# Three blocks of features an expert instead of four, in the gated experts of an image tower

## The edit

The block of the last 64 gate features and the one of the last 64 up features become one block of 128: its rows 0 to 63 are up features, its rows 64 to 127 gate features. An expert has three blocks (gate 0 to 127, up 0 to 127, the shared one) in three banks; experts alternate between two sets of three banks. The splits write the parts of the weights in the new order of columns, with two instructions in place of each one. The loads, their order and the down product stay as they are.

```diff
@@ gated_experts
-                self._gated_up(self.unit(), 0, [0, HALF], D, 2 * (e % 2), HALF)
+                self._packed_up(self.unit(), e)
@@
+def packed_banks(c, e):
+
+    return [c.bank[i] for i in ((0, 1, 2), (3, 6, 7))[e % 2]]
@@ class TensorSide
+    def _packed_up(self, w, e):
+        c = self.c
+        self.whole()
+        self.pe.wait_ge(self.sem["hid_ready"], self.at("hid_ready", -2 if e else 0))
+        if e == 1:
+            self.pe.wait_ge(self.sem["gap_ready"], self.at("gap_ready"))
+        for i, bank in enumerate(packed_banks(c, e)):
+            m = self.wide(bank[:, :], w, slice(i * P, i * P + P))
+            if i:
+                m.then_inc(self.sem["gu_ready"], 1)
@@ class ScalarSide
+    def _packed_up(self, w, e):
+        c = self.c
+        gate, _, rest = packed_banks(c, e)
+        for i, (bank, rows) in enumerate(((gate, slice(0, P)), (rest, slice(HALF, P)))):
+            self.act.wait_ge(self.sem["gu_ready"], self.at("gu_ready", i + 1))
+            self.act.wait_ge(self.sem["hid_ready"], self.at("hid_ready", i - 1))
+            self.act.activation(c.hid[rows, 1, i, :], bank[rows, :], ACT.Silu).then_inc(self.sem["silu_ready"], 1)
@@ class VectorSide
+    def _packed_up(self, w, e):
+        c, v, at = self.c, self.dve, 2 * (e % 2)
+        _, up, rest = packed_banks(c, e)
+        self.dve.wait_ge(self.sem["down_ready"], self.at("down_ready"))
+        for i, (bank, rows, to) in enumerate(((up, slice(0, P), slice(0, P)), (rest, slice(0, HALF), slice(HALF, P)))):
+            self.dve.wait_ge(self.sem["silu_ready"], self.at("silu_ready", i + 1))
+            v.tensor_tensor(c.hid[to, 0, at + i, :], c.hid[to, 1, i, :], bank[rows, :], ALU.mult).then_inc(
+                self.sem["hid_ready"], 1)
@@ class PoolSide
+    def _packed_up(self, *a):
+        self.split_late("silu_ready", 1)
@@ split
-        self.pool.tensor_scalar(hi, raw, 1.0, 1.0, ALU.mult, ALU.mult).then_inc(self.sem["half_split"], 1)
+        for a, h, _ in self.blocks(u, raw, hi, lo):
+            m = self.pool.tensor_scalar(h, a, 1.0, 1.0, ALU.mult, ALU.mult)
+        m.then_inc(self.sem["half_split"], 1)
         self.pool.wait_ge(self.sem["half_split"], u + 1)
-        self.pool.tensor_tensor(lo, raw, hi, ALU.subtract).then_inc(self.sem["split_ready"], 1)
+        for a, h, l in self.blocks(u, raw, hi, lo):
+            m = self.pool.tensor_tensor(l, a, h, ALU.subtract)
+        m.then_inc(self.sem["split_ready"], 1)
+
+    def blocks(self, u, raw, hi, lo):
+
+        if not UNITS[u][0].startswith("L2m"):
+            return [(raw, hi, lo)]
+        a = raw.rearrange("p (c w n) -> p c w n", c=2, w=2)
+        both = [x.rearrange("p (c n) -> p c n", c=2) for x in (hi, lo)]
+        first = [x[:, :, 0:2 * P].rearrange("p c (w n) -> p c w n", w=2) for x in both]
+        last = [x[:, :, 2 * P:].rearrange("p c (w n) -> p c w n", w=2) for x in both]
+        return [(a[:, :, :, 0:P], *first), (a[:, :, ::-1, P:], *last)]
```

More of the change, by code:

```diff
@@ L658, in _gated_up, with _packed_up @@
     def _gated_up(self, *a): pass
+    def _packed_up(self, *a): pass
     def _clear_repeats(self): pass
```

## What the kernel has to compute

```python
E, H, D = 8, 192, 192
g = jax.nn.silu(jnp.einsum('bsd,edh->bseh', x, w_gate))
u = jnp.einsum('bsd,edh->bseh', x, w_up)
expert_out = jnp.einsum('bseh,ehd->bsed', g * u, w_down)
routed = jnp.einsum('bse,bsed->bsd', dense_g, expert_out)
...
return alpha * shared + (1.0 - alpha) * routed
```

## The kernel as it stood

| what | value |
|---|---|
| median of 3 runs | 1206.3 us |
| lowest and highest run | 1201.87 and 1209.54 us |
| profiled execution, its own time | 1199.06 us |
| its span | 1197.3 us |
| PE busy | 1099.1 us (92%) |
| DVE busy | 540.1 us (45%) |
| ACT busy | 436.3 us (36%) |
| POOL busy | 461.0 us (39%) |
| chain that ended last: PE, DVE, ACT | 78%, 12%, 4% |

### Profiler output for the unedited kernel

How to read it: one execution, slowest core, us unless ns; L and a number is a source line. 1 busy time by engine, 2 the same in 40 slices (tenths; PEclk the granted TensorE clock), 3 DMA queues, 4 the chain that set the end, 5 groups by cost and what they waited for, 6 DMA issues and landing times.

```text
span 1197.3 us, 17962 instructions
## 1 busy us (share of the span) xinstructions
PE 1099.1 (92%) x6724; PEld 909.0 (76%) x6724; DVE 540.1 (45%) x1746; ACT 436.3 (36%) x1097; POOL 461.0 (39%) x497
## 2 busy tenths in 40 slices
PE   7799998899899999999989989999877999988898
PEld 5566886677787889997678678999556788766788
DVE  7253637676546320024644642000775443475431
ACT  1232317557157232215824822221322211165321
POOL 6220606465455333335534633332322324254420
PEclk8698999999999999999999989999998999999989
DMA  5201430020200212332010011222200013201110
GB/s 180 104 1 55 131 129 28 1 99 2 93 1 2 71 69 93 146 119 73 2 61 33 2 47 65 96 96 74 95 1 21 20 59 123 93 1 44 51 47 14
DMA packets 20592, 72.98 MB, mean 61 GB/s; under 512 B 2414, under 2 KB 8174, under 8 KB 20250
## 3 DMA queue, kind: packets, MB, share of 16 engines
q1 hardware_dynamic: 19352, 67.42, 16.1%
q10 hardware_dynamic: 578, 4.20, 0.9%
q0 software_dynamic: 576, 0.22, 0.1%
HBM read 71.41 MB, written 0.42 MB: 60 GB/s over the span
## 4 chain that ended last, share of the span: by engine, by line
PE 78%; DVE 12%; ACT 4%; issue 3%; POOL 2%; DMA 0%; DVEq 0%; POOLq 0%; ACTq 0%
PE bank L712 70%; PE bank L1005 5%; DVE xs L1628 1%; DVE stats L1558 1%; ACT prob L1396 1%; POOL parts L1994 1%; ACT xs L1327 1%; PE bank L822 1%; DVE probT L1898 1%; ACT probT L1257 1%; POOL rstd L2005 1%; PE bank L825 1%; DVE ve L1567 1%; DVE mv L1561 1%; PE bank L824 1%
## 5 line engine op out<-in xcount | busy, mean ns | idle before, releaser
L712 PE MATMUL bank<-xs,parts 128*128 128x512 f32 (+1 forms) x1800 | 376.5, 363 | 32.1 <-DVE xs L1628 8.2
L712 PEld LDWEIGHTS bank<-xs,parts 128*128 128x128 f32 x1800 | 297.9, 192 | 95.3 <-issue 20.4
L712 PE MATMUL bank<-wts,hid 128*128 128x192 f32 (+1 forms) x1584 | 265.9, 328 | 1.2 <-ACT hid L1366 0.8
L712 PEld LDWEIGHTS bank<-wts,hid 128*128 128x128 f32 x1584 | 260.4, 191 | 5.7 <-issue 1.1
L1992 POOL TENSOR_SCALAR parts<-raw 128x1536 fp32r<-128x1536 f32 (+5 forms) x60 | 79.0, 1316 | 351.8 <-PE bank L712 125.1
L1994 POOL TENSOR_TENSOR parts<-raw,parts 128x1536 fp32r<-128x1536 f32 (+5 forms) x60 | 181.3, 3022 | 5.0
L2015 POOL TENSOR_SCALAR prob<-prob,rden 128x256 f32<-128x256 f32 x288 | 132.5, 481 | 76.0 <-DVE rden L1679 76.0
L1375 ACT ACTIVATE hid<-bank 128x512 f32<-128x512 f32 x120 | 70.5, 599 | 175.9 <-PE bank L712 175.4
L2005 POOL TENSOR_TENSOR rstd<-ve,neghalfs 128x2 f32<-128x2 f32 x40 | 28.1, 703 | 226.0 <-DVE ve L1567 102.4
L1718 DVE SCALAR_TENSOR_TENSOR x<-bank,cw,x 128x192 f32<-128x192 f32 x64 | 23.7, 412 | 179.9 <-PE bank L712 179.8
L712 PE MATMUL bank<-hid 64*128 64x256 f32 (+2 forms) x592 | 83.4, 401 | 3.6 <-ACT prob L1396 3.0
(11 more groups left out here) (250 smaller groups left out, 1304.4 us busy)
## 6 DMA issues: line engine op xcount, KB each, us to landing
raw<-in_T1m_up SPq DMA_DIRECT2D x8, 768.0 KB, 5.4
raw<-in_T3m_up SPq DMA_DIRECT2D x8, 768.0 KB, 5.4
wts<-in_T1m_down SPq DMA_DIRECT2D x8, 576.0 KB, 3.9
wts<-in_T3m_down SPq DMA_DIRECT2D x8, 576.0 KB, 3.8
bias<-bias_rows SPq DMA_DIRECT2D x2, 1536.0 KB, 12.2
raw<-in_T_q SPq DMA_DIRECT2D x4, 768.0 KB, 5.9
raw<-in_T_k SPq DMA_DIRECT2D x4, 768.0 KB, 5.7
raw<-in_T_v SPq DMA_DIRECT2D x4, 768.0 KB, 4.2
```

What stands on the lines that cost most here:

```text
L712: return self.pe.matmul(out, lhsT, rhs, start=first, stop=last)
```

## Forecast, written ahead of the run

TensorE was taken as the limit, only just, with the load and split loop nearly as long. Some 1.1 us each for experts 0, 1 and 7, about 3.4, with slack 3 to 4.5, gave 1202.5 us, range 1197 to 1209.

## On the chip

Change in run time: -0.55%.

The changed kernel takes 1200.45 us (median of 20 runs, 1191.0 to 1206.91), the kernel before 1206.59 us (median of 20 runs, 1196.76 to 1211.97). The medians lie 6.1 us apart; the ratio over all the runs is 0.9945, with a 95% interval of 0.992 to 0.9969, so the change saves 6.6 us, between 3.7 and 9.7.

A forecast was written before the change was run, and what follows sets the result against it.

The forecast's parts named there:

- What TensorE alone would give: Gate and up matmuls, five of twenty removed: 1.13 us less per expert, period 6.14 us, 9 us over eight experts.
- A second chain, of load and split: Expert weights: load queued behind a down-weight load, then split, until the matmuls; 6.9 us against TensorE's 7.27, not shortened.
- this chain would set the period of experts 3 to 7 at 7.3 us: Experts 3 to 7: load and split take 7.3 us, TensorE waits about 1.2 us in each, nothing gained there.
- The price of the split: Splits on GpSimd: two more instructions, 199 ns fixed cost each, lengthen the loop of load and split by 0.4 us.
- The strongest way to the other side: GpSimd splits at half pace, 5.5 us not 2.7: loop 9.6 us, 12 us lost, time about 1215; no separate chance.

## Review

### Why the prediction was right, and where a step failed

The time (1202.5 us forecast, 1200.45 measured) and the direction, within 1% and a little faster, were right. The saving, 3.8 us forecast and 6.6 measured, was too small. The gap is hard to see in the time, since the whole saving is smaller than the spread of the runs (1191.0 to 1206.91 us); that the time came so near is in part luck. Among the experts, where the two can be compared at full clock, about 3.8 us were forecast and 7.58 measured, and most of what was missed is one step, told below.

**Main cause of the result.** TensorE sets the pace among the eight experts, and five of each expert's twenty gate and up matmuls are gone. With the weight loads issued early enough that nothing waits, the experts took 58.26 us with four blocks and 48.93 with three: 9.33 us, 1.17 an expert. In the kernel as changed they went from 59.10 to 51.52 us, 7.58 saved and not 9.33, because 2.95 us of waits for weights appeared where there had been 0.88. The sum closes: 48.93 + 2.95 - 0.35 = 51.53, where 0.35 are five times the 0.07 us by which the matmuls after a short wait run shorter. Compared at one mean granted clock, 0.960, the whole kernel is 7.7 us faster, an estimate from a straight line through each kernel's runs.

**What TensorE alone would give, 1.13 us an expert and 9 us in all: right.** It measured 1.17 and 9.33. The Trainium skill, page "TensorE: Matmul & The Clock Gate", section "Back-to-back issue gap", gives about 216 ns for an isolated matmul of 512 columns at full clock and about 131 ns in a sustained stream with weight loads. By the first figure five make 1.08 us, by the second 0.66, both estimates. The measured 1.17, 233 ns for each matmul, is near the first and far from the second, and it decides.

**A second chain, of load and split, nearly as long as TensorE's work: right, and decisive for what was lost.** The load of an expert's gate and up weights stands in the queue behind a down-weight load that waits for an earlier down product. With the two loads of each expert issued in the other order, so that the gate and up weights leave a period sooner, all waits went and the changed kernel took 1191.76 us, ratio 0.9897. The Trainium skill, page "DMA: Bandwidth & Descriptors", section "Anatomy of one DMA — SWDGE (gpsimd) path", says that a semaphore wait of a DMA happens on the issuing sequencer, before dispatch. The trace agrees for the queue of SyncE: the second load is issued 0.37 us after the first each time the first was held (981.06 and 981.43 us), though its own buffer had long been free.

**That this chain would set the period of experts 3 to 7 at 7.3 us, so that they gain nothing: wrong.** This is the failed step. The prediction counted the load's issue from the start of the current expert's products, 0.70 us behind it in the trace of before, and so had TensorE wait about 1.2 us ahead of each of five experts. But the issue hangs on the end of the down product in front of those products. When TensorE waits, the products start late and the down product does not: expert 4's load left at 981.43 us, 0.33 us ahead of expert 3's products at 981.76. So a wait ahead of one expert does not delay the next expert's load, only that of the expert after. The length of the chain was about right: from the point where the next products could have begun, over load and split, to their late start it took 6.9 to 7.5 us for experts 3 to 7. But it closes over two experts. For experts 5 and 7 it took 6.89 and 7.08 us, and the products and the down product between take 6.02 and 6.04; the sum, 26.03 us, is four periods, 6.51 us each, as measured from expert 3 to expert 7: (1007.79 - 981.76) / 4. Had each period been the whole chain, those of experts 4 to 7 (7.23, 6.89, 7.46 and 7.08 us) would have made 28.66. The waits were 1.04, 0.17, 0.69, 0.73 and 0.32 us, 2.95 in place of some 5.8. With splits made 2 us longer, experts 3, 5 and 7 waited about 3 us each, 4 and 6 not at all.

**The price of the split, 0.4 us: mis-sized.** It rose by 0.29 us, from 2.73 to 3.02. With the weights laid out in the new order beforehand, so that two instructions do, the experts took 50.41 instead of 51.52 us in one run; by its trace about 0.9 us of that is the split and 0.3 are loads that landed earlier.

**The strongest way to the other side, reordered columns at half the pace of GpSimd: did not happen.** The two subtractions take 2.00 us together, the one of before 1.82.

**A wait that the kernel before already had: left out.** It cost 0.88 us ahead of expert 4 in the profiled execution, where one load came late; with the loads issued sooner the experts took 58.26 us instead of 59.10. The forecast started from a kernel without waits, and this is a smaller part of what it missed.

**The rest of the kernel.** Outside the experts the instructions are the same, but the same 994 matmuls behind them took 173.0 us in one profiled execution and 177.5 in the one of the changed kernel, at granted clocks of 0.98 and 0.95. This is why the profiled spans show only 3.3 us of the 7.58. No run shows that the difference belongs to the change: with the loads reordered, the changed kernel took 172.9 us there, at 0.98.

### What to carry to other kernels

Before calling a chain of waits a loop, find the event that starts it and ask whether that event moves when the engine waits; if it lies ahead of the wait, the delay is shared by several turns, and a period is the mean over them, not the longest way. When an engine with little slack is made faster, look first at what is queued ahead of its next load: here three lines of order were worth another 2.6 us among the experts. Compare the stretch that changed at full clock, or runs at equal granted clock, when a change is worth less than the runs' spread.

### What the runs showed of the hardware

- Short waits left TensorE's clock alone: in the experts of the changed kernel, with waits up to 1.04 us, the granted clock is 1.00. With the splits made 2 us longer TensorE waited about 3 us three times, and the clock fell each time: the stretches of 5 us after the waits have means of 0.67 to 0.69, a mix of the levels 2.4 and 1.2 GHz, and each lost another 1.3 to 1.5 us. A wait of 3 us thus cost about 4.5.
- The time follows the clock outside the experts as well. The kernel before ran from 1198.01 us (mean clock 0.969) to 1209.88 (0.956) in twelve runs, some 9 us for a hundredth of clock.
- The split that waits for a load of 384 KB of weights began between 3.06 and 3.64 us after the load's issue in the changed kernel, and once 4.62 us after it in the kernel before (985.13 to 989.75 us), which caused that kernel's only wait among the experts.
- Cutting one GpSimd subtraction of 768 columns in two, of 512 and 256, cost 0.18 us (2001 ns for 1824); taking the columns in another order cost nothing that shows (728 ns for 256 columns, 730 in order).
